# Down products of two mixtures turned round: activations stationary, VectorE weights the experts into x

### What does this kernel compute?

```python
x = x + _L0_gnn_ref(_layernorm(x), adj, weight, bias)
    # relu([x, adj_norm @ x] @ weight + bias)
x = x + _L0_ffn_ref(_layernorm(x), router_w, router_b, W1, b1, W2, b2)
    # E=32, H=32, only the argmax expert: relu(relu(x @ W1[i] + b1[i]) @ W2[i] + b2[i])
x = x + _L1_gnn_ref(_layernorm(x), adj, nodemask, W, b, a1, a2, att_b)
    # h = x @ W.T + b; sigmoid(s1_i + s2_j) * adj, row-normalised, times h
x = x + _L1_ffn_ref(_layernorm(x), gamma, beta, Wr, br, W1, b1, W2, b2)
    # E=8, H=256, every expert e is computed, w_full is nonzero for the top two:
    # h = gelu(xn @ W1[e] + b1[e]); y = y + (h @ W2[e] + b2[e]) * w_full[..., e, None]
```

### What was edited?

- Down products: the activations become the stationary operand and W2 the moving one, one product for each node tile, all in fp32. The result lies node by feature, as x does. `back`, the feature-by-node copies and the fp32r split of W2 of layer 4 are gone.
- Layer 4: the weight is applied behind the product. For each expert and tile VectorE computes x = y_e * w_e + x straight from PSUM (`accumulate`); each graph has two banks for this in turn. `spread_weight`, `scaled`, `rounded` and the rests of the hidden units are gone. The biases come from four small products and one addition.
- Layer 2: graph B too is worked in two halves of 256 nodes (16 units of half the width, where it had 8).
- `hid` has 10 buffers where it had 6. The rounding of W1 of layer 4 goes from VectorE to ScalarE, the rest of W1 of layer 2 from GpSimd to VectorE.
- The loads have a new order (the adjacency of A right behind x of A), adjacencies come in halves, `first` is issued by ScalarE's queue, and the spreading matrices are not loaded.
- The order of the work on every engine is written anew.

```diff
-UNITS = ([("K", A, u, HALF[h]) for h in range(HALVES) for u in range(C0N)] + [("K", B, u, ALL) for u in range(C0N)]
-         + [("F", g, u, ALL) for g in range(G) for u in range(C1N)])
-F_FIRST = [UNITS.index(("F", g, 0, ALL)) for g in range(G)]
-K_LAST = [UNITS.index(("K", A, C0N - 1, HALF[1])), UNITS.index(("K", B, C0N - 1, ALL))]
-HELD = 6
-PARTS = 6
-
-VECTOR_RESTS = (30, 36, 42, 43, 44, 45, 46, 47, 48, 49, 50, 51, 52, 53, 54)
-W1_CUTS = 8
+UNITS = ([("K", g, u, h) for g in range(G) for h in range(HALVES) for u in range(C0N)]
+         + [("F", g, u, None) for g in range(G) for u in range(C1N)])
+F_FIRST = [UNITS.index(("F", g, 0, None)) for g in range(G)]
+K_LAST = [[UNITS.index(("K", g, C0N - 1, h)) for h in range(HALVES)] for g in range(G)]
+ENDING = len(UNITS) - PER_E1
+HELD = 10
+W1_CUTS = 4
+CUT = E1 * H1 // W1_CUTS
+CUT_UNITS = C1N // W1_CUTS
...
@@ -153,14 +149,18 @@
 
 
         hid = sb("hid", [P, HELD, N])
-        hid_h = sb("hid_h", [P, PARTS, N], F32R)
-        hid_l = sb("hid_l", [P, PARTS, N], F32R)
 
 
         up = [ps(f"up{i}", [P, BANK]) for i in range(2)]
         wide = [ps(f"wide_{g}", [P, NT * CW]) for g in "ab"]
         tiles = [w[:, :].rearrange("p (t c) -> p t c", t=NT) for w in wide]
-        acc = [w[:, 0:BANK] for w in wide]
+        acc0 = [[w[:, h * BANK:h * BANK + HN].rearrange("p (t d) -> p t d", t=HT) for h in range(HALVES)] for w in wide]
+        acc1 = [[w[:, b * BANK:(b + 1) * BANK].rearrange("p (t d) -> p t d", t=NT) for b in range(2)] for w in wide]
+        ending = up[ENDING % 2][:, :].rearrange("p (t d) -> p t d", t=NT)
+
+        def summed_in(g, e, t):
+
+            return ending[:, t] if g == UNITS[ENDING][1] and e == E1 - 1 and t >= HT else acc1[g][e % 2][:, t]
...
+            load_x(eng, A, 0)
+            load_x(eng, A, 1)
+            load_adj(eng, A, 0)
+            load_adj(eng, A, 1)
+            load_x(eng, B, 0)
+            load_x(eng, B, 1)
+            load(eng, raw_0up[:, :], w0up_d, w0up_in)
+            load(eng, later[:, 0:EARLY_N], later_d[:, 0:EARLY_N], early_in)
+            load(eng, consts[:, :], consts_d[:, 0:CHOICE_N], choice_in)
+            load(eng, raw_0dn[:, :], w0dn_d, w0dn_in)
+            load_adj(eng, B, 0)
+            load_adj(eng, B, 1)
+            load(eng, later[:, EARLY_N:], later_d[:, EARLY_N:], later_in)
+            load(eng, raw_up[:, :], w1up_d, w1up_in)
+            load(eng, raw_dn[:, :], w1dn_d, w1dn_in)
...
+            def down0(n):
+
+                _, g, u, h = UNITS[n]
+                need("w0dn_in", w0dn_in, 16)
+                need("hid_ok", hid_ok, n + 1)
+                if u == C0N - 1:
+                    need("pool_step", pool_step, BIASES_DONE // 2)
+                for t in part_of(n)[1]:
+                    at = slice(t * P, (t + 1) * P)
+                    last = mm(acc0[g][h][:, t % HT, :], hid[:, n % HELD, at], raw_0dn[:, u * D:(u + 1) * D],
+                              start=(u == 0 and t % HT == 0), stop=False, skip_group_check=True)
+                    if u == C0N - 1:
+                        last = mm(acc0[g][h][:, t % HT, :], sel0_t[g][:, at], b20[:, :], start=False, stop=True,
+                                  skip_group_check=True)
+                last.then_inc(down_ps, 1)
...
+            def down_product(n, t, start, stop):
+
+                _, g, u, _ = UNITS[n]
+                at = slice(t * P, (t + 1) * P)
+                return mm(summed_in(g, u // PER_E1, t), hid[:, n % HELD, at], raw_dn[:, u * D:(u + 1) * D],
+                          start=start, stop=stop, skip_group_check=True)
+
+            def down1(n):
+
+                _, g, u, _ = UNITS[n]
+                e = u // PER_E1
+                if u % PER_E1 == 0 and e >= 2:
+
+                    need(f"acc_ok{g}", acc_ok[g], e - 1)
+                units, where = [n], range(NT)
+                if n >= ENDING:
+
+                    units = range(ENDING, len(UNITS))
+                    where = range((n - ENDING) * HT, (n - ENDING + 1) * HT)
+                down_ready(units[-1])
+                for t in where:
+                    for m in units:
+                        first_one = m % PER_E1 == 0 and t == where[0]
+                        last = down_product(m, t, first_one, m % PER_E1 == PER_E1 - 1)
+                last.then_inc(down_ps, 1)
 
             def project1(g, h):
...
-            def spread_weight(g, e):
-
-                if e == 0:
-                    eng.wait_ge(w3_t_ok[g], 1)
-                if e >= 2:
-
-                    eng.wait_ge(scaled_ok, scaled_by(F_FIRST[g] + (e - 1) * PER_E1 - 1))
-                mm(spread_ps(g, e), spread_w[e], w3_t[g][:, :], start=True, stop=True).then_inc(spread_ok[g], 1)
+            def bias_products(g):
+
+                need("pool_step", pool_step, BIASES_DONE)
+                eng.wait_ge(w3_t_ok[g], 1)
+                for t in range(NT):
+                    at = slice(t * P, (t + 1) * P)
+                    last = mm(tr[g][:, at], w3_t[g][:, at], b21[:, :], start=True, stop=True)
+                last.then_inc(bias_ps[g], 1)
...
-            def rounded(n):
-                eng.wait_ge(scaled_ok, scaled_by(n))
-                if n >= PARTS + F_FIRST[A]:
-
-                    eng.wait_ge(down_ps, n - PARTS + 1)
-                at = UNITS[n][3]
-                act(hid_h[:, n % PARTS, at], hid[:, n % HELD, at], ACT.Copy).then_inc(hid_hi, 1)
-
-            def result(k, g, h):
-
-                eng.wait_ge(down_ps, (F_FIRST[g] + C1N) if k else K_LAST[g] + 1)
-                at = slice(h * HN, (h + 1) * HN)
-                act(feat[g][:, at], acc[g][:, at], ACT.Copy if k else ACT.Relu).then_inc(feat_ok[g], 1)
-
             def sigmoid(g, j):
-                if j == 0:
-                    eng.wait_ge(s2_ok[g], 1)
-                    eng.wait_ge(s1_ps[g], 1)
+                need(f"s2_ok{g}", s2_ok[g], 1)
+                need(f"s1_ps{g}", s1_ps[g], 1)
                 act(sgm[g][:, j, :], tr[g][:, :], ACT.Sigmoid, bias=s2c[g][:, j:j + 1]).then_inc(sgm_ok[g], 1)
 
-            def round_weight(pair, src, came, done):
-                eng.wait_ge(came, 16)
-                act(pair[0][:, :], src, ACT.Copy).then_inc(done, 1)
-
-
+            def up0_rounded():
+                eng.wait_ge(w0up_in, 16)
+                act(w0up[0][:, :], raw_0up[:, :], ACT.Copy).then_inc(w0up_hi, 1)
+
+            def up1_rounded(c):
+                at = slice(c * CUT, (c + 1) * CUT)
+                need("w1up_in", w1up_in, 16)
+                act(w1up[0][:, at], raw_up[:, at], ACT.Copy).then_inc(w1up_hi, 1)
+
+
+            load(eng, first[:, 0:2 * P], first_d[:, 0:2 * P], ident_in)
+            load(eng, first[:, 2 * P:FIRST_N], first_d[:, 2 * P:FIRST_N], first_in)
...
-            def scaled(n):
-
-                _, g, u, _ = UNITS[n]
-                e = u // PER_E1
-                eng.wait_ge(spread_ok[g], e + 1)
-                eng.wait_ge(hid_ok, n + 1)
-                v.tensor_tensor(hid[:, n % HELD, :], hid[:, n % HELD, :], spread_ps(g, e), ALU.mult
-                                ).then_inc(scaled_ok, 1)
-
-            def rest(n):
-
-                eng.wait_ge(hid_hi, scaled_by(n))
-                take_rest(v, n).then_inc(vector_lo, 1)
-
-            def finished(g, h):
-                at = slice(h * HT, (h + 1) * HT)
-                eng.wait_ge(back_ps[g], HALVES + h + 1)
-                v.tensor_tensor(xs[g][:, at], tiled(spot(g, h)), xs[g][:, at], ALU.add).then_inc(res_ok[g], 1)
-
-            def split_weight(pair, src, came, done, cut):
-
-                at = slice(cut * E1 * H1 // W1_CUTS, (cut + 1) * E1 * H1 // W1_CUTS)
-                eng.wait_ge(came, 16)
-                step(v.tensor_copy(pair[0][:, at], src[:, at]))
-                v.tensor_tensor(pair[1][:, at], src[:, at], pair[0][:, at].bitcast(F32), ALU.subtract).then_inc(done, 1)
+            summed = [0, 0]
+
+            def accumulate(g, e, where=range(NT)):
+
+                if e:
+                    need(f"acc_ok{g}", acc_ok[g], e)
+                eng.wait_ge(down_ps, F_FIRST[g] + PER_E1 * e + (where[-1] // HT if UNITS[ENDING][1] == g and e == E1 - 1
+                                                                else 1) + 1)
+                for t in where:
+                    last = v.scalar_tensor_tensor(xs[g][:, t], summed_in(g, e, t), wsel[g][:, t, e:e + 1], xs[g][:, t],
+                                                  ALU.mult, ALU.add)
+                if e < E1 - 1:
+                    last.then_inc(acc_ok[g], 1)
+                    summed[g] += 1
+                else:
+                    last.then_inc(res_ok[g], 1)
+
+            def add_biases(g):
+
+                eng.wait_ge(bias_ps[g], 1)
+                if summed[g]:
+                    need(f"acc_ok{g}", acc_ok[g], summed[g])
+                step(v.tensor_tensor(xs[g][:, :, :], tr[g][:, :].rearrange("p (t d) -> p t d", t=NT), xs[g][:, :, :],
+                                     ALU.add))
+
```

(280 more changed lines are left out.)

691 lines of the change are left out of this document (248 added, 443 removed).

### What does the profiler show before the change?

One profiled execution on the slowest core, in us unless ns is written; L12 is line 12 of the kernel. 1 busy time (PEld: TensorE's weight loads), 2 busy tenths in 40 slices (PEclk: granted clock), 3 DMA queues, 4 the chain that ended last, 5 costly groups with the idle time before them and its releaser, 6 DMA issues.

```text
span 137.7 us, 2068 instructions; the slowest of 8 cores (132.7 to 137.7 us)
## 1 busy us (share of the span) xinstructions
PE 123.7 (90%) x648; PEld 94.2 (68%) x648; DVE 108.5 (79%) x350; ACT 76.9 (56%) x144; POOL 43.5 (32%) x59
## 2 busy tenths in 40 slices
PE   6676978999998999999979999995599999999991
PEld 2266968898897568745657689772487776777860
DVE  1780799999956899987699988999929549997952
ACT  4040332275753649035588999928443489988710
POOL 5430581121600400040206970929436306000210
PEclk9997799999999999999999999999655899999999
DMA  3799999600000000000000000000000000000013
GB/s 104 147 299 303 310 348 351 212 2 0 5 0 0 2 0 2 5 0 0 0 0 2 0 0 5 0 0 2 0 0 0 0 0 0 7 0 0 0 38 114
DMA packets 2459, 7.78 MB, mean 56 GB/s; under 512 B 272, under 2 KB 1296, under 8 KB 1936
## 3 DMA queue, kind: packets, MB, share of 16 engines
q1 hardware_dynamic: 2448, 7.65, 17.9%
HBM read 7.12 MB, written 0.52 MB: 56 GB/s over the span
## 4 chain that ended last, share of the span: by engine, by line
PE 77%; DVE 9%; issue 6%; DMA 4%; ACT 2%; SPq 1%; DVEq 0%; ACTq 0%
PE up L350 8%; PE up L352 7%; PE up L351 7%; PE wide_a L468 5%; PE wide_b L468 5%; PE wide_a L393 4%; DMA first<-in_first 4%; PE wide_b L350 3%; PE wide_b L502 3%; PE wide_b L351 3%; PE wide_b L352 3%; PE up L443 3%; PE wide_a L502 3%; PE wide_b L393 3%; PE wide_a L350 2%
## 5 line engine op out<-in xcount | busy, mean ns | idle before, releaser
L752 ACT ACTIVATE hid<-up,later 128x512 f32<-128x512 f32 (+1 forms) x56 | 34.2, 626 | 20.8 <-PE up L352 7.4
L220 POOL TENSOR_TENSOR hid_l<-hid,hid_h 128x512 fp32r<-128x512 f32 x17 | 21.9, 1302 | 28.7 <-ACT hid_h L760 28.7
L760 ACT ACTIVATE hid_h<-hid 128x512 fp32r<-128x512 f32 x32 | 18.9, 626 | 2.5 <-DVE hid L1081 2.4
L270 POOL TENSOR_TENSOR rstd_a<-var_a,half 128x2 f32<-128x2 f32 x8 | 5.8, 720 | 28.0 <-DVE var_a L926 27.8
L220 DVE TENSOR_TENSOR hid_l<-hid,hid_h 128x512 fp32r<-128x512 f32 x15 | 11.9, 832 | 0.0
L270 POOL TENSOR_TENSOR rstd_b<-var_b,half 128x2 f32<-128x2 f32 x8 | 5.8, 722 | 19.2 <-DVE var_b L926 19.1
L350 PE MATMUL up<-xt_h_a,w1up_h 128*128 128x512 f32 x16 | 8.0, 499 | 0.9 <-ACT hid L752 0.9
L468 PE MATMUL wide_a<-hid,raw_0dn 128*128 128x256 f32 x32 | 8.3, 382 | 0.0
L1081 DVE TENSOR_TENSOR hid<-hid,wide_b 128x512 f32<-128x512 f32 x8 | 5.2, 680 | 3.6 <-PE wide_b L527 3.0
L350 PE MATMUL wide_a<-hid_h,w1dn_h 128*128 128x512 f32 x16 | 7.8, 488 | 0.0
L468 PE MATMUL wide_b<-hid,raw_0dn 128*128 128x512 f32 x16 | 7.6, 598 | 0.0
(11 more groups left out here) (262 smaller groups left out, 325.0 us busy)
## 6 DMA issues: line engine op xcount, KB each, us to landing
adj_a<-in_adj SPq DMA_DIRECT2D x1, 1024.0 KB, 8.5
adj_b<-in_adj SPq DMA_DIRECT2D x1, 1024.0 KB, 14.0
raw_up<-in_w1up SPq DMA_DIRECT2D x1, 1024.0 KB, 19.4
raw_dn<-in_w1dn SPq DMA_DIRECT2D x1, 1024.0 KB, 21.0
consts<-in_consts SPq DMA_DIRECT2D x1, 544.0 KB, 15.1
later<-in_later SPq DMA_DIRECT2D x1, 523.0 KB, 10.0
raw_0up<-in_w0up SPq DMA_DIRECT2D x1, 512.0 KB, 11.1
raw_0dn<-in_w0dn SPq DMA_DIRECT2D x1, 512.0 KB, 16.2
```

The costliest lines, as they stand in the source:

```text
L220: return eng.tensor_tensor(hid_l[:, n % PARTS, at], hid[:, n % HELD, at], hid_h[:, n % PARTS, at].bitcast(F32), ALU.subtract)
L270: eng.tensor_tensor(rstd[g][:, at], var[g][:, at], half[:, at], ALU.pow).then_inc(rstd_ok[g], 1)
L752: act(hid[:, n % HELD, at], up[n % 2][:, at], func, bias=col(bias, u, u + 1)).then_inc(hid_ok, 1)
L760: act(hid_h[:, n % PARTS, at], hid[:, n % HELD, at], ACT.Copy).then_inc(hid_hi, 1)
```

### What were the times without the change?

| what | us |
|---|---|
| time, median of 3 runs (137.09 to 139.01) | 137.94 |
| the profiled execution's own time | 139.46 |
| span of its slowest core (7), granted clock 0.950 | 137.7 |
| span of its fastest core (5), granted clock 0.996 | 132.7 |
| TensorE busy (90% of the span), 648 matmuls | 123.7 |
| VectorE busy (79%) | 108.5 |
| ScalarE busy (56%) | 76.9 |
| GpSimd busy (32%) | 43.5 |

### What was predicted before the run?

TensorE was taken to bound the kernel, busy for 123.7 of 137.7 us. Sum: 137.9 + 3.3 (TensorE's work) - 2.5 (waits) - 4 (clock) - 1.2 (end) - 0.5 (start) = 133.0 us, range 128.5 to 138.5.

### What happened to the run time?

The edit saved 5.7% of the run time.

| | before | after |
|---|---|---|
| median of 4 runs, us | 138.47 (137.09 to 139.45) | 130.82 |
| ratio of the undisturbed runs (95% interval) | | 0.943 (0.936 to 0.950) |
| span of the slowest core, its granted clock | 137.7, 0.950 | 129.7, 0.987 |
| a core at full clock (5 before, 1 after) | 132.7 | 128.3 |

One of the four executions after took 146.5 us, with the cores of one die at a low clock; the ratio leaves it out. The fall is 7.65 us where 4.9 were forecast (137.9 to 133.0).

A forecast was written before the change was run, and what follows sets the result against it.

The forecast's parts named there:

- TensorE sets the time, and its own work grows.: Whole kernel: TensorE is busy 123.7 of 137.7 us and bounds it; its own work grows by about 3.3 us.
- Down products of layer 4, +8.3 us.: Layer 4 on TensorE: a unit goes from 0.69 to 0.95 us, which over 32 units adds 8.3 us.
- Spreads -3.7, turns back -1.8.: TensorE: sixteen spreads go at 0.23 us each (-3.7 us), sixteen turns back at perhaps 0.11 us each (-1.8 us).
- Halving B's layer 2, +0.5.: TensorE's work in layer 2 of graph B: halving it costs some 0.5 us.
- Waits, -2.5 us, because VectorE is relieved.: Stretch 90 to 100 us: TensorE's 3.05 us standstill for normalised rows should mostly go as VectorE loses work, -2.5 us.
- The clock, about -4 us on the slowest core.: Behind that wait: the low clock, 0.86 then 0.63, costs 5.1 us and mostly goes, about -4 us.
- The end, -1.2 us.: Start of the last down product to span end: 4.5 us becomes about 3.3 without copy and turn, -1.2 us.
- The earlier adjacency, -0.5 us.: Start of the kernel: loading the adjacency earlier should give about 0.5 us.
- The new order.: No term in the sum; only the counter-case names new waits in the order, +1.5 us for one, giving 141 us.

### Why was the prediction right in direction and too small in size?

The main cause: the change takes GpSimd's 17 subtractions of 128x512 out of layer 4, among them those that ran while graph B's rows and weights were prepared. While GpSimd ran one, VectorE's operations on two SBUF inputs, its casts and its `tensor_scalar` operations stood still, 0.99 us for one of 128x4 (0.20 without), 2.34 us for two normalisations (0.60 without), and TensorE waited for the results. With 11 of these subtractions cut to 8 columns and nothing else changed, the kernel before fell by 4.3% (ratio 0.957, 0.947 to 0.966), of the 5.7% of the whole change. With 17 idle subtractions, whose results nobody reads, put into the kernel after, it rose from 130.82 to 134.39 us (from 0.943 to 0.975 of the kernel before), and to 136.15 (0.989) where one also stood in the way of a GpSimd operation that was needed. In the old order with turned products and light VectorE work the same cut of 11 was worth only 1.5 points, since TensorE's late waits fell by 1.7 us there and not by 4.1: the effect is not a constant, it depends on how early TensorE arrives.

- *TensorE sets the time, and its own work grows.* Right. From start to start at full clock, its work went from 118.1 to 120.4 us, +2.3 where +3.3 was forecast; 1.2 of the 2.3 are longer warm-up products on zeros, which had no term.
- *Down products of layer 4, +8.3 us.* Too high by a third. Read plainly from starts they went from 24.3 to 27.9 us, +3.6, but the pass behind a spread or behind fp32 products carries part of their time; with that given back they went from 23.1 to 29.3 us, +6.2. A unit was put at 0.69 us before and cost 23.1 / 32 = 0.72. After, it was put at 0.95 from the busy time of the attention gather's group (3.8 us for 32 records), which holds the pipeline's latency: the same 32 records follow one another in 3.57 us, 0.89 for a unit's eight. A unit after cost 29.3 / 32 = 0.92. With the turned products alone in the kernel before, the same reading gives 23.1 to 29.2 us.
- *Spreads -3.7, turns back -1.8.* The first right, the second a little small: 3.7 us of spreads and 2.3 us of turns are gone, time that stood with their neighbours included. The four small bias products took over the old ones' 0.9 us.
- *Halving B's layer 2, +0.5.* Near: with time given back, the up products of layer 2 stayed at 15.7 us and its down products went from 14.0 to 14.7, which includes the turned form for both graphs.
- *Waits, -2.5 us, because VectorE is relieved.* This step failed, in size and in cause. The late waits fell by 5.8 us, from 6.0 to 0.2. Their place was named rightly, but VectorE's load was not what made them: with its 47 operations on hidden units cut to 8 of 512 columns, VectorE's busy time fell by about 20 us, the late waits stayed at 6.0 and the time fell by only 1.4% (ratio 0.986, 0.976 to 0.995). With 11 of GpSimd's 17 subtractions cut they fell to 1.9. The last 1.7 us, waits for ScalarE, went with the rest of the change, and no run shows by which part of it. VectorE's 9.86 us busy in the stretch from 90 to 100 us was read as the cause. But 1.7 us of it were two normalisations that were held (2.33 us for 0.60), and in the 4 us ahead of it three operations took 3.57 us where they take 1.0 elsewhere, so that B's rows came late. With GpSimd's subtractions cut, VectorE was still busy for 9.12 of these 10 us (core 5), and TensorE did not wait at all. GpSimd's 5.13 us stood in the same row and was not read.
- *The clock, about -4 us on the slowest core.* Near. At full clock the spans went from 132.7 to 128.3 us (-4.4), on the slowest cores from 137.7 to 129.7 (-8.0). Of the 3.6 us between them 0.6 lie ahead of the first up product of layer 2; behind it the slow core took 3.0 us more than the one at full clock before (111.9 and 108.9) and as much as it after (103.4), so 3.0 us are clock. The two cores compared before had the same 3.05 us of idle TensorE in the stretch from 90 to 100 us; one kept the full clock and the other fell to a mean of 0.63 in the next stretch. The fall does not follow from the pause alone.
- *The end, -1.2 us.* Right: from the end of the last down product to the end of the span 4.1 us before and 2.8 after. It is counted in part a second time, as the last turns back lie in this stretch: behind TensorE's very last product only 0.1 us fell.
- *The earlier adjacency, -0.5 us.* Wrong: the first up product of layer 2 starts 0.5 to 1.1 us later (25.80 to 26.32 on the slowest cores, 23.8 to 24.9 on those at full clock). The first gather starts sooner on the slowest core (9.76 us, 11.62 before) but not at full clock (11.09, 10.58 before); on the slowest core the second half of graph B's adjacency is waited for (1.1 us), and two more warm-up products were written into this part.
- *The new order.* The prediction gave it no term. A kernel with the old order but the turned products, spreads of 8 columns and short hidden-unit work on VectorE and GpSimd took 136.39 us (0.988 of the kernel before) with 121.8 us of work and 2.0 of late waits; the kernel after takes 130.82 (0.943) with 120.4 and 0.2. Order, buffers, turns back and end share what lies between. They were not tried one by one, and their parts stay open.

At full clock the budget closes: +2.26 us for work, -5.86 for late waits, -0.62 for waits ahead of them, -0.14 behind the last product, together -4.36, as the spans differ (132.69 and 128.34).

### What carries over to other kernels?

Read VectorE's busy time against GpSimd's: where a tiny VectorE operation lasts until the GpSimd operation beside it ends, VectorE is held, and making VectorE's list shorter did next to nothing here. An elementwise job moved to GpSimd to relieve VectorE is not free; keep it away from the rows that TensorE waits for. Cost a stream of matmuls by the distance between starts and not by a group's busy time, and where kinds change look at the next product too: part of the cost stands there.

### What did the runs show of the hardware?

- A GpSimd subtraction of 128x512 fp32 takes 1.28 us and can hold VectorE for as long: 1.26 us for 128x2 (0.17 alone), 1.25 for 128x32 (0.19 alone), 1.15 for a cast to 128x96 (0.21 alone). Operations with one matrix in PSUM are untouched: four weightings with one SBUF and one PSUM matrix took 1.13 us beside it (kernel after with idle subtractions, none ahead of GpSimd's part of B's weights, core 3, at 91.18) and 1.13 without (kernel after, core 0, at 92.06).
- Four fp32 products of 128 columns, each with a new stationary operand, cost hardly more than one fp32 product of 512 columns with a single one: their eight records start 0.112 us apart inside a stream, 0.89 us in all, and four products of 512 columns took 3.43 us to the next start (kernel before, core 5, 56.64 to 60.07), 0.86 each.
- A bf16 product of 512 columns that stands ahead of an fp32r pass is followed after 0.04 us, and the pass then keeps TensorE 0.42 us instead of 0.23: the product costs 0.23 us, and most of it is seen in its neighbour.
- Cutting 20 us of VectorE's load gave 1.4% and left the late waits as they were. Cutting 11 GpSimd operations of 1.3 us gave 4.3%, 6 us: 4.4 us on a core at full clock, where TensorE's waits went, and more on the slowest core, where the clock dipped before.
